# Spreading the roots of three layer norms through DRAM instead of through a diagonal and a matmul

## The diff under test

The norms of the two gate passes and of the mix become a SentNorm. Its roots (128 x 4) are stored to a row of 512 values in DRAM by one DMA, and a second DMA, issued when the first has landed, reads that row into all 128 partitions. Diagonal, spread matmul and copy are dropped from the three, and the scaling waits for the second DMA. The issues stand on SyncE. The norms in front of and inside the attention stay as they were.

```diff
+class SentNorm(Norm):
+    def __init__(self, common, tag, x_bank, y_bank, depth):
+        Norm.__init__(self, common, tag, x_bank, y_bank, depth)
+        self.depth = depth
+        self.row = common["nc"].dram_tensor(tag + "_roots", (B, T), F32, kind="Internal").ap()
+        self.sent = common["sem"](tag + "_sent")
+        self.back = common["sem"](tag + "_back")
+
+    def send(self, sp, b):
+        sp.wait_ge(self.rooted, b + 1)
+        sp.dma_start(self.row[b, :].rearrange("(k p) -> p k", p=128), self.set("small", b)[:, 4:8],
+                     allow_slow_non_contiguous=True).then_inc(self.sent, 16)
+        sp.wait_ge(self.sent, 16 * (b + 1))
+        if b >= self.depth:
+            sp.wait_ge(self.scaled, b - self.depth + 1)
+        sp.dma_start(self.set("spread", b), self.row[b, :].unsqueeze(0).broadcast_to([128, T])).then_inc(
+            self.back, 16)
+
+    def scale(self, dve, b):
+        dve.wait_ge(self.back, 16 * (b + 1))
+        dve.tensor_tensor(self.m["xn"][:, b, PAD:], self.x_bank(b), self.set("spread", b),
+                          ALU.mult).then_inc(self.scaled, 1)
...
                     if v == LAST_UNIT:
-                        pe.wait_ge(gate_pass.norm.fetched, EARLY + GatePass.AHEAD)
+                        pe.wait_ge(gate_pass.norm.guarded, EARLY + GatePass.AHEAD)
...
+                    if now == UNITS and s == SEND - 1:
+                        for b in range(EARLY + GatePass.AHEAD):
+                            gate_pass.norm.send(sp, b)
...
@@ GatePass
-        self.norm = Norm(m, tag + "_norm", ...)
+        self.norm = SentNorm(m, tag + "_norm", ...)
@@ open_tensor
-        for b in range(self.AHEAD):
-            self.norm.spread_out(pe, b)
@@ turn_tensor
-        if ahead < B:
-            self.norm.spread_out(pe, ahead)
@@ turn_scalar
-                if k == 0:
-                    self.norm.square(act, ahead)
-                else:
-                    self.norm.fetch(act, ahead)
+            if ahead < B and k == 0:
+                self.norm.square(act, ahead)
@@ turn_vector
                 else:
-                    self.norm.diag(dve, ahead)
                     self.norm.scale(dve, ahead)
...
@@ first_gates, and the same for all batches in second_pass
+        @block.sync
+        def _(sp):
+            for b in range(EARLY + GatePass.AHEAD, B):
+                gate_pass.norm.send(sp, b)
...
@@ output_norm_and_mix
-    norm = Norm(m, "norm3", lambda b: x3, lambda b: stats, 2)
+    norm = SentNorm(m, "norm3", lambda b: x3, lambda b: stats, 2)
-                if b1 is not None:
-                    norm.spread_out(pe, b1)
-                if b1 is not None:
-                    norm.fetch(act, b1)
+        @block.sync
+        def _(sp):
+            for b in range(B):
+                norm.send(sp, b)
-                if b1 is not None:
-                    norm.diag(dve, b1)
```

More of the change, by code:

```diff
@@ L891, in __init__ @@
         self.m, self.ff, self.state = m, ff, state
-        self.norm = Norm(m, tag + "_norm", lambda b: psum[:, 4 + b % 2, :], lambda b: psum[:, 6 + b % 2, :], 2)
+        self.norm = SentNorm(m, tag + "_norm", lambda b: psum[:, 4 + b % 2, :], lambda b: psum[:, 6 + b % 2, :], 2)
         self.z = sem(tag + "_z")
@@ L956, in open_scalar @@
             self.norm.square(act, b)
-        for b in range(self.AHEAD):
-            self.norm.fetch(act, b)
     def turn_scalar(self, act, b):
@@ L978, in open_vector @@
             self.norm.guard(dve, b)
-        for b in range(self.AHEAD):
-            self.norm.diag(dve, b)
         for b in range(self.AHEAD):
```

## What the kernel has to compute

```python
def _layernorm(x, axis=-1, eps=1e-05):
    m = jnp.mean(x, axis=axis, keepdims=True)
    v = jnp.var(x, axis=axis, keepdims=True)
    return (x - m) / jnp.sqrt(v + eps)

x = x + attention(_layernorm(x))      # 16 heads, window of 64, pairwise gelu logits
x = x + ffn(_layernorm(x))            # gates over the 8 batches, then tanh
x = x + wkv_mix(_layernorm(x))        # k, v, r, running maximum, two decaying sums
x = x + ffn(_layernorm(x))

def ffn(x):                           # scan over the first axis (8 steps)
    def step(c, xt):
        ft = sigmoid(xt @ wf.T + c @ uf.T + bf)
        it = sigmoid(xt @ wi.T + c @ ui.T + bi)
        gt = tanh(xt @ wc.T + c @ uc.T + bc)
        return ft * c + it * gt, None
    c_final, _ = lax.scan(step, c0, x)
    return tanh(x @ wo.T + c_final @ uo.T + bo)
```

## Baseline

| what | value |
|---|---|
| median of 3 runs | 1561.92 us |
| the profiled execution | 1558.7 us, span 1556.9 us |
| granted TensorE clock, mean of the span | 0.877 |
| busy PE, DVE, ACT, POOL | 1144.7, 1210.0, 1150.3, 1153.9 us |
| DMA packets | 191604, 86.76 MB |

### Profiler output for the unedited kernel

One profiled execution on the slowest core, in us unless ns is written; L12 is line 12 of the kernel. 1 busy time (PEld: TensorE's weight loads), 2 busy tenths in 40 slices (PEclk: granted clock), 3 DMA queues, 4 the chain that ended last, 5 costly groups with the idle time before them and its releaser, 6 DMA issues. The chain is left out here.

```text
span 1556.9 us, 20952 instructions
## 1 busy us (share of the span) xinstructions
PE 1144.7 (74%) x7974; PEld 460.3 (30%) x7974; DVE 1210.0 (78%) x1385; ACT 1150.3 (74%) x865; POOL 1153.9 (74%) x606
## 2 busy tenths in 40 slices
PE   6778766966696588669666966886684798665498
PEld 3222101321132123213211321232132575222275
DVE  6676778969896988789698969887986553799744
ACT  3887999979996999799889979997992213434143
POOL 7998999998898989889988989898880101556310
PEclk9998978989798889979997989899797898877599
DMA  2342721341143226114411431261243000000001
GB/s 79 55 71 52 151 54 28 83 95 43 32 96 78 48 47 133 36 35 99 106 40 32 95 82 44 40 144 35 56 91 82 3 6 0 0 1 0 1 1 54
DMA packets 191604, 86.76 MB, mean 56 GB/s; under 512 B 177552, under 2 KB 178576, under 8 KB 188688
## 3 DMA queue, kind: packets, MB, share of 16 engines
q1 hardware_dynamic: 191504, 85.42, 24.8%
HBM read 45.26 MB, written 40.11 MB: 55 GB/s over the span
## 5 line engine op out<-in xcount | busy, mean ns | idle before, releaser
L740 POOL TENSOR_TENSOR diff<-table 128x976 f32<-128x976 f32 (+15 forms) x512 | 1033.8, 2063 | 101.9 <-PE psum L516 92.5
L592 ACT ACTIVATE diff<-diff,posb 128x1952 f32<-128x1952 f32 (+15 forms) x512 | 933.3, 1902 | 19.4 <-DVE diff L698 18.4
L516 PE MATMUL psum<-diff,outw 128*32 128x512 f32 (+15 forms) x4096 | 580.4, 644 | 234.0 <-ACT diff L592 233.7
L698 DVE TENSOR_TENSOR diff<-table,psum 128x976 f32<-128x976 f32 (+15 forms) x512 | 578.6, 1151 | 44.5 <-PE psum L516 44.4
L516 PEld LDWEIGHTS psum<-diff,outw 128*32 128x32 f32 x4096 | 85.0, 113 | 443.6 <-ACT diff L592 416.9
L310 POOL TENSOR_TENSOR diff<-diff,weights 128x4 f32<-128x4 f32 x28 | 33.2, 1190 | 194.5 <-DVE diff L305 194.5
L439 PE MATMUL psum<-weights,band 128*128 128x128 f32 x512 | 134.9, 358 | 30.1 <-DVE side L646 28.6
L439 PEld LDWEIGHTS psum<-weights,band 128*128 128x128 f32 x512 | 96.4, 237 | 202.7 <-issue 148.5
L646 DVE COPY side<-psum 128x512 f32<-128x512 f32 x128 | 86.9, 683 | 11.3 <-PE psum L439 11.3
L607 DVE COPY stage<-psum 128x512 f32<-128x512 f32 x128 | 87.7, 685 | 10.0 <-PE psum L516 10.0
L327 ACT COPY diff<-psum 128x512 f32<-128x512 f32 x28 | 16.4, 586 | 100.5 <-PE psum L322 100.5
(11 more groups left out here) (121 smaller groups left out, 1169.9 us busy)
## 6 DMA issues: line engine op xcount, KB each, us to landing
logit_scratch<-stage SPq DMA_DIRECT2D x512, 64.0 KB, 2.0
band<-logit_scratch SPq DMA_DIRECT2D x64, 256.0 KB, 5.2
table<-logit_scratch SPq DMA_DIRECT2D x32, 192.0 KB, 3.9
value_scratch<-side SPq DMA_DIRECT2D x64, 64.0 KB, 2.0
residual<-logit_scratch SPq DMA_DIRECT2D x16, 256.0 KB, 4.8
value<-value_scratch SPq DMA_DIRECT2D x8, 512.0 KB, 3.6
xn<-logit_scratch SPq DMA_DIRECT2D x16, 256.0 KB, 4.7
residual<-xT SPq DMA_DIRECT2D x2, 1024.0 KB, 7.7
```

The lines of the kernel that those rows point to most:

```text
L516: mm = pe.matmul(logit_ps[32 * b:32 * b + 32, q % 2, t0:], outw[:, d, :], diff[:, (SLOTS * u + s) % RING, b, t0:], start=False, stop=(d == ...
L592: act.activation(v, v, ACT.Gelu, bias=posb[:, s:s + 1]).then_inc(gelu_done, 1)
L698: dve.tensor_tensor(diff[:, n % RING, 0:nb, t0:], table[:, u % 2, 0:nb, PAD + t0 - s:TP - s], own_ps[u % 2][:, :, t0:], ALU.subtract).then ...
L740: pool.tensor_tensor(diff[:, n % RING, nb:, t0:], table[:, u % 2, nb:, PAD + t0 - s:TP - s], table[:, u % 2, nb:, PAD + t0:], ALU.subtract ...
```

## Timing with the edit

Run time went up by 14.1%.

The kernel became slower by 220 us: 1782.59 us (median of 4 runs, 1774.65 to 1787.87) against 1562.09 us before. The ratio is 1.1407, with a 95% interval of 1.1364 to 1.145. I had forecast 1575 us, with a range up to 1602.

A forecast was written before the change was run, and what follows sets the result against it. A new VectorE loop through the transfers, about 8.4 us against TensorE's 7.79, was to bound gate turns. Twelve turns 7 us, openings 4, mix plus 1: summed as plus 12 to 13, giving 1575 us, range 1560 to 1602.

The forecast's parts named there:

- the store of the roots: Per changed norm, a store of 512 four-byte pieces: estimated 2.1 us, after a 64 KB store in 512 pieces that landed in 2.0.
- slow four-byte pieces: Downside case: if four-byte pieces take 3 us and more, each added microsecond costs some 20 us.
- The read: Per changed norm, the 256 KB read behind the store: estimated 2.8 us, as a 264 KB read had landed in 2.8.
- The loop: Gate turns: scaling 0.64, three steps 1.4, guard 0.24, root 1.12, transfers 5.0; about 8.4 us against 7.79, twelve turns 7 us.
- assumed 5.0: Root end to scaling through both transfers: store 2.1 plus read 2.8 plus 0.1 for signals, 5.0 us.
- The slope: Whole kernel: with slow four-byte pieces, each added microsecond costs some 20 us.
- the half microsecond: Mix, full turns: transfers back at about 5.0 us against 5.5, so each wins 0.5 us (six: 3 us).
- The first turns: Mix: two first turns, with nothing to hide behind, lose 2 us each; with the full turns' gain, plus 1.
- my 5.5 us: Mix, before the change: root end to scaling taken as 5.5 us, of which the diagonal is 1.75.
- The openings: Each opening of a gate pass waits 2.2 us longer: 4 us in all.

## Afterwards

### Why the prediction was wrong: the store of the roots

**The main cause, in one term.** The changed kernel sends 512 roots to DRAM as 512 separate pieces of 4 bytes, side by side, and waits until they are written. I put this store at 2.1 us. It took 9.0 us (median of the 16 in the gate passes) and 10.0 (the 8 of the mix). With the pieces 64 bytes apart in place of 4, and nothing else altered, it landed in 1.8 to 1.9 us and the kernel fell from 1736.55 to 1578.09 us (both runs read a row of an input where the roots belong, with a transfer of the same size, and each was made once). This one distance is 158 of the 220 us.

**The step that failed.** I took 2.0 us from a store of the same kernel with 512 pieces of 128 bytes, and let the number of pieces stand for the cost of pieces of 4 bytes side by side. The Trainium skill, in "DMA: Bandwidth & Descriptors", section "Rules for kernel authors", says that a strided last dimension becomes one descriptor per element; the trace agrees, with 528 packets. But the count alone was not what cost: in the slow store and in the fast one all packets had passed by 1.3 to 1.5 us after the issue. In the slow one about 7 us of silence follow before the semaphore comes, in the fast one about 0.5. The Trainium skill, same page, section "Anatomy of one DMA — SWDGE (gpsimd) path", says of DMAs that GpSimd issues that the semaphore is updated only once the last byte is confirmed in the target memory. These stores are issued by SyncE, and their traces too put the time behind the last packet. The Trainium skill, in the section "Specifications" of that page, says that below 512 bytes a read-modify-write takes place; here pieces of 4 bytes landed in 1.8 us once they lay apart, so being small is not by itself what costs. I had written that slow four-byte pieces would cost some 20 us for each microsecond, and named only 3 us and more for them. The range ended at 1602 us all the same, which by that price leaves room for a store of some 3.5 us.

**The read.** I put it at 2.8 us, from a load of 264 KB. It landed in 5.0 us in the gate passes and 4.1 in the mix. With a row of an input in place of the row of roots it landed in 3.2 us, and the kernel took 1736.55 us in place of 1782.59: 46 us, to within some 10. Part of these belongs to the store, which in the same run landed 0.6 to 1.0 us sooner, 8.4 and 9.0 in place of 9.0 and 10.0. By 16 and 8 landings the read became 36 us shorter and the store 18. Why the store lands sooner when its row is not read back stays open. The rest, about 16 us (1578.09 - 1562.09; 21 us against the 1556.8 that the kernel before took on the chip of that run), is what the change costs with both transfers at ordinary speed.

**The loop was right.** I forecast that VectorE's wait at the end of each gate turn closes a ring (scaling, three steps, guard, root, two transfers) and takes over from TensorE as the limit. It did: a turn lasts 16.9 us, of which 13.8 lie between the end of the root and the next scaling. I had counted 3.4 us of other work in the ring; it is 3.1. With the pieces 64 bytes apart, root end to scaling took 5.1 us in one turn (1529.82 to 1534.92; I had assumed 5.0), that turn and its neighbours lasted 7.9 to 8.2 us (forecast 8.4), and the whole kernel took 1578 us (forecast 1575). That this total comes so close to the forecast is in part luck: the turns cost less than I put and the openings more.

**The slope was nearly right too.** Each added microsecond was to cost some 20 us. The way grew from the assumed 5.0 to 13.8 us, and the time by 208 us over the forecast, 24 us for each. The seven mix turns lost 9.0 us each, although the mix was to hide the transfers behind other work: it hides about 5 us and no more. With the fast store a full turn of the mix took 16.8 us (1390.97 to 1407.78 from root to root) against 17.4 before (1375.67 to 1393.09), the half microsecond that I had forecast as a gain. The first turns lost about what the full ones won, as forecast, and from the first root of the mix to the last it took 108.0 us against 107.8. Two of the figures behind the forecast were read slightly wrong, without weight for the outcome: root end to scaling took 2.82 us before in a gate turn, where I wrote 2.84, and in the mix my 5.5 us began at the start of the diagonal (1359.79) and not at the end of the root (1359.48), from where it is 5.75.

**The openings were set too low.** I forecast 2.2 us more for each. Even with the fast store the first root of the second pass stood 17.1 us ahead of the third (1487.60 to 1504.70), against 13.2 before: 3.9 more. In the first pass it was 4.0 more (17.5 against 13.5). In the kernel as changed the first opening took 18.0 us more and the second 15.8, as the second store is issued only when the first has landed (the issues stand in one order on SyncE), and two norms thus pay one behind the other. The second store, beside which the first read runs, is the slowest of its pass, 12.1 us in the first (from its issue at 1221.97 to that of its read at 1234.09).

**TensorE's clock** is a consequence and not a cause in the gate turns. After TensorE had nothing to do from 1249 us on, the granted clock fell from 1.0 to 0.5 (2.4 to 1.2 GHz) between 1251.4 and 1251.9, and the next twelve matmuls of the inputs, from 1258.28 on, took 4.68 us in place of 2.84. But VectorE's next scaling came only at 1274.68 and had waited 14.13 us for its read, and not for these matmuls. What the lower clock costs outside the gate turns, no run separated.

### What to carry to other kernels

Before a DMA goes onto a path that waits for it, look at how its pieces lie in the memory that it writes, not at its bytes or its packets: a 2 KB store of neighbouring 4-byte pieces landed in 9 to 10 us here, the same pieces 64 bytes apart in 1.8 to 1.9, and in runs of 16 bytes per partition in 1.4 to 1.6. If the layout forces single elements side by side, write each partition's run as it lies and undo the order where the data is read on chip (0.36 us for each scaling here). A transfer may only replace on-chip work of 2.8 us where the program has time to hide it; in a ring of one batch it is paid in full, once per turn.

### What the runs showed of the hardware that was not expected

- The landing of a store of 512 pieces of 4 bytes by their distance in DRAM: 4 bytes 8.4 and 9.0 us (gate passes, mix), 16 bytes 2.6 and 2.5, 64 bytes 1.8 and 1.9, 576 bytes 1.8 and 1.8. The packets themselves had passed about 1.3 to 1.5 us after the issue with 4 as with 64 bytes. That writes into one short stretch wait for one another fits this, but it was not seen directly, and no run shows how long such a stretch is: the whole region that the pieces cover grows with their distance, from 2 KB to 288. Over the 1.8 us of pieces alone it is 0.44 us for each further piece where 16 share 64 bytes, and 0.27 where 4 do. Four pieces to 64 bytes landed in 2.6 us when there were 512 of 4 bytes, and in 1.6 when there were 128 of 16, so the number to a stretch is not the whole rule.
- The read of 256 KB landed in 2.8 us from 128 different rows of an input, in 3.1 to 3.2 from one row of it 128 times, in 3.7 to 3.8 from the row of roots stored in runs of 16 bytes, and in 5.0 and 4.1 from that row stored in single pieces. So repeating a row costs about 0.3 us, and the rest hangs on the row of roots and on how it was stored. Whether it is slow because it was just written, or because of where it lies, stays open; no run separated these.
